# A decoder layer: batch 0's tail spread through attention, projections ahead of values, last pair and tail written out

## What was changed

1. In attention, TensorE's projection of a step stands ahead of its values.
2. Batch 0's output projection, tokens, second norm and quantization, and the weights' quantization and transposes, stand at fixed steps of groups 9 to 14. Several scalings move from DVE to ScalarE. Buffers are laid out anew; `w1`, `w2` are loaded over batch 0's values, and the biases earlier.
3. The last group is written out: its last two steps' exponentials are summed on TensorE (`last_sums`), and batch 1's output projection starts before the last values.
4. The tail is a written-out list for each engine, with three buffer sets (`SETS`) and banks `TILE_BANKS` in place of two; its first tiles stand ahead of batch 1's tokens.

```diff
-SLOTS, PAIR = 3, 2
+SLOTS, PAIR, SETS = 3, 2, 3
+        TILE_BANKS = (0, 2, 5)
+        EARLY = PAIRS - 2
 # TensorE
+            def last_sums():
+                pe.wait_ge(norm_step, 2 * (GROUPS - 2) + 1)
+                pe.wait_ge(sum_done, ADDS * (GROUPS - 1) + 2)
+                for t in range(PAIR):
+                    for h in range(2):
+                        pe.matmul(ps[AD * h:AD * (h + 1), 6], ones[:, 0:AD], e_sum[:, t, h], start=t == 0, stop=False)
+                pe.wait_ge(clip_done, LAST + 1)
+                for t in range(PAIR):
+                    for h in range(2):
+                        mm = pe.matmul(ps[AD * h:AD * (h + 1), 6], ones[:, 0:AD], e_buf[:, LAST % SLOTS, t, h], start=False, stop=t == PAIR - 1)
+                mm.then_inc(den_done, 1)
-            for u in range(LAST):
+            for u in range(LAST - STEPS + 1):
                 g, step = divmod(u, STEPS)
                 scores(u + 1)
                 if step == 1 and g:
                     sums(g - 1)
-                values_sum(u)
-                if step != 2 and g + 1 < GROUPS:
+                if step != 2:
                     n = PROJ_STEPS[step]
                     project((g + 1) // PAIRS, g + 1, (g + 1) % 2, n, PROJ_BANKS[n])
+                values_sum(u)
+                if g in (9, 10, 11, 13, 14) and step == 2:
+                    pe.wait_ge(qk_done, 3 * (g + 1) + 3)
+                if (g, step) == (9, 2):
+                    ...
+                    attended(0, 0, 7)
+                if (g, step) == (9, 3):
+                    pe.wait_ge(ot_done, 1)
+                    attended(0, 1, 7)
+                if (g, step) == (10, 2):
+                    tokens(0, 7)
+                if (g, step) == (10, 3):
+                    pe.wait_ge(ln2_step, 2)
+                    tokens(1, 7)
+                if (g, step) == (11, 2):
+                    weight_sums()
+                if g in (13, 14) and step >= 2:
+                    ff_weights(2 * (g - 13) + step - 2)
+            scores(LAST - 2)
+            pe.wait_ge(wqt_done, 4)
+            whole_tokens(0)
+            scores(LAST - 1)
+            sums(GROUPS - 2)
+            values_sum(LAST - 3)
+            scores(LAST, (0,))
+            values_sum(LAST - 2)
+            scores(LAST, (1,))
+            pe.wait_ge(norm_done, GROUPS - 1)
+            pe.wait_ge(att_lo, PAIRS + EARLY)
+            attended(1, 1, 4, range(0, EARLY))
+            last_sums()
+            values_sum(LAST - 1)
+            values_sum(LAST)
+            hidden(0)
+            pe.wait_ge(att_lo, GROUPS - 1)
+            attended(1, 1, 4, range(EARLY, PAIRS - 1))
+            hidden(1)
+            pe.wait_ge(xqt_done, 1)
+            attended(1, 0, 7, range(0, PAIRS - 1))
+            pe.wait_ge(att_lo, GROUPS)
+            attended(1, 0, 7, range(PAIRS - 1, PAIRS))
+            attended(1, 1, 4, range(PAIRS - 1, PAIRS))
+            hidden(2)
+            tokens(2, 7)
+            tokens(3, 4)
+            turned(0)
+            result(0)
+            ...
 # ScalarE, in the loop over steps
+                if (g, step) == (9, 2):
+                    attended(0, 0, 7)
+                if (g, step) == (9, 3):
+                    attended(0, 1, 7)
+                if g == 10 and step >= 2:
+                    weight_sizes(step - 2, 0)
+                    weight_sizes(step - 2, 1)
+                if (g, step) == (11, 3):
+                    weights_scaled(0)
+                if (g, step) == (12, 1):
+                    token_norms(range(BT))
+                if (g, step) == (12, 2):
+                    weights_scaled(1)
+                if (g, step) == (12, 3):
+                    weights_whole(0)
+                if (g, step) == (13, 0):
+                    squares(range(BT))
+                if (g, step) == (14, 0):
+                    weights_whole(1)
+                if (g, step) == (14, 1):
+                    token_rounded(range(0, 2))
+                ...
 # DVE, behind the last clip
+            output_base(0)
+            norm(GROUPS - 1)
+            hidden(0)
+            result_lower(GROUPS - 1)
+            hidden(1)
+            sizes(0)
+            mean_square(0)
+            sizes(1)
+            mean_square(1)
+            scale(0)
+            scale(1)
+            hidden(2)
+            whole(0)
+            token_sums(1, range(4, 6), (7, 4))
+            ...
```

More of the change, by code:

```diff
@@ L408, in _, with token_root @@
                 pool.tensor_tensor(ln_rstd[:, cols], ln_v[:, cols], half[:, cols], ALU.pow).then_inc(ln_r, 1)
-            for b in range(B):
+            def token_root(b):
                 cols = slice(BT * b, BT * (b + 1))
@@ L414, in _, with size_root, hidden_root, tile_root @@
                 pool.tensor_tensor(ln_rstd[:, cols], ln_v[:, cols], half[:, cols], ALU.pow).then_inc(ln2_r, 1)
+            def size_root(b):
+                cols = slice(BT * b, BT * (b + 1))
                 pool.wait_ge(f_var, b + 1)
                 pool.tensor_tensor(f_rms[:, cols], f_ms[:, cols], half[:, cols], ALU.pow).then_inc(f_r, 1)
-            def hidden_root(i, j):
-                pool.wait_ge(h_stat, 2 * i + 2)
+            def hidden_root(i):
+                j = i % SETS
+                pool.wait_ge(h_mean, i + 1)
                 pool.tensor_tensor(h_rms[:, j:j + 1], h_ms[:, j:j + 1], half[:, 0:1], ALU.pow).then_inc(h_r, 1)
-            def tile_root(i, j):
+            def tile_root(i):
+                j = i % SETS
                 pool.wait_ge(y3_step, 3 * i + 3)
                 pool.tensor_tensor(y_rstd[:, j:j + 1], y_var[:, j:j + 1], half[:, 0:1], ALU.pow).then_inc(y3_r, 1)
[L426 to L440, removed]
+            token_root(0)
+            size_root(0)
+            hidden_root(0)
+            hidden_root(1)
+            token_root(1)
+            hidden_root(2)
+            tile_root(0)
+            size_root(1)
+            tile_root(1)
+            hidden_root(3)
+            tile_root(2)
+            hidden_root(4)
+            tile_root(3)
+            hidden_root(5)
+            tile_root(4)
+            hidden_root(6)
+            hidden_root(7)
+            tile_root(5)
+            tile_root(6)
+            tile_root(7)
         @block.scalar
@@ L556, in _, with exps @@
                 x1_upper(g)
-            def exps(u):
+            def exps(u, tiles=range(PAIR)):
                 if u >= SLOTS:
@@ L562, in exps @@
                 act.wait_ge(m_step, 2)
-                for t in range(PAIR):
+                for t in tiles:
                     act.wait_ge(s_done, PAIR * u + t + 1)
@@ new lines, in token_norms, with squares @@
+            def token_norms(tiles):
+                for i in tiles:
+                    act.wait_ge(shift_done, i // BT + 1)
+                    act.activation(x1[:, i], x1[:, i], ACT.Identity, bias=shift[:, i:i + 1], scale=ln_rstd[:, i:i + 1]).then_inc(x2_done, 1)
+            def squares(tiles):
+                for i in tiles:
+                    act.wait_ge(x2_done, i + 1)
+                    if i >= 2:
+                        act.wait_ge(f_sq, i - 1)
+                    act.activation(sq_x[:, i % 2], x1[:, i], ACT.Square, accum_out=f_ss[:, i:i + 1]).then_inc(f_sq, 1)
@@ new lines, in token_rounded, with whole_tokens @@
+            def token_rounded(tiles):
+                for i in tiles:
+                    act.wait_ge(f_scale, 6 * (i // BT) + 6)
+                    act.wait_ge(qk_pe, 3 * (GROUPS - 1) + 1)
+                    if i >= BT:
+                        act.wait_ge(xq_done, i - BT + 1)
+                    act.activation(xq_f[:, i % BT], x1[:, i], ACT.Identity, bias=round_at, scale=f_rc[:, i:i + 1]).then_inc(xf_done, 1)
+            def whole_tokens(b):
+                act.wait_ge(xq_pe, b + 1)
+                act.activation(xq_t[:, BT * b:BT * (b + 1)], ps[:, 7].bitcast(BF16).rearrange("p (i k r) -> p i k r", i=BT, k=DK),
+                               ACT.Copy).then_inc(xqt_done, 1)
@@ L614, in ff_weights @@
[L614 to L631, removed]
-            tables(GELU_SET)
[L633 to L636, removed]
-                act.wait_ge(h_pre, i + 3)
+            tables(GELU_SET)
@@ L651, in tile @@
-                if ahead == 2:
-                    hidden(i + 2, j)
-            squares(0)
-            for n in range(2):
-                ff_weights(n)
-            attended(1, 1)
-            for n in range(2, 4):
-                ff_weights(n)
-            whole_tokens(0)
-            hidden(0, 0)
-            squares(1)
-            act.wait_ge(f_sq, TT)
-            hidden_squares(0, 0)
-            whole_tokens(1)
-            hidden(1, 1)
-            with act.Fori(0, TT // 2 - 1) as it:
-                for j in range(2):
-                    tile(2 * it + j, j)
@@ L670, in _ @@
-            for j in range(2):
-                tile(TT - 2 + j, j, 1 - j)
```

(283 more changed lines are left out.)

404 lines of the change are left out of this document (184 added, 220 removed).

## The computation

```python
y = mamba2(x)                      # chunked scan, 16 heads of 32, state 16
x1 = layernorm(x + y)
q = (x1 @ Wq), k, v = ctx @ Wkv    # 16 heads of 64, 1024 keys
a = softmax(mask(q @ k.T * 0.125)) @ v
x2 = layernorm(x1 + a @ Wo + bo)
def bitlinear(x, w, b):            # both quantized
    xn = x * rsqrt(mean(x * x) + eps)
    xq = clip(round(xn * 127 / absmax(xn))) / scale
    wq = clip(round(w / mean(abs(w))), -1, 1) * mean(abs(w))
    return xq @ wq.T + b
h = gelu(bitlinear(x2, w1, b1))    # 1024 wide
out = layernorm(x2 + bitlinear(h, w2, b2))
```

## Baseline

| what | value |
|---|---|
| median of 3 runs | 588.62 us (588.2 to 590.25) |
| profiled execution, its time and span | 589.75 us, span 588.0 us |
| TensorE (PE) busy | 520.7 us, 89% |
| VectorE (DVE) busy | 467.7 us, 80% |
| ScalarE (ACT) busy | 338.1 us, 57% |
| GpSimd (POOL) busy | 60.2 us, 10% |
| mean granted TensorE clock | 0.942 |

### Profiler output for the unedited kernel

One profiled execution on the slowest core, in us unless ns is written; L12 is line 12 of the kernel. 1 busy time (PEld: TensorE's weight loads), 2 busy tenths in 40 slices (PEclk: granted clock), 3 DMA queues, 4 the chain that ended last, 5 costly groups with the idle time before them and its releaser, 6 DMA issues.

```text
span 588.0 us, 7747 instructions
## 1 busy us (share of the span) xinstructions
PE 520.7 (89%) x2938; PEld 294.9 (50%) x2939; DVE 467.7 (80%) x614; ACT 338.1 (57%) x424; POOL 60.2 (10%) x65
## 2 busy tenths in 40 slices
PE   5798898997989999999999999999999997963563
PEld 3344676775864444544454445444544434741332
DVE  4696397875375888898889889998898899578994
ACT  1776766644035666566656666666566673164772
POOL 4000034244310000000000000000000000014111
PEclk9899899999898999999999999999999998995865
DMA  5316210002301000000000000040000001000000
GB/s 148 142 22 122 52 35 19 20 1 72 109 0 36 1 19 18 19 1 18 20 18 2 19 18 19 11 150 20 18 1 0 1 1 43 3 1 0 19 28 27
DMA packets 25652, 18.71 MB, mean 32 GB/s; under 512 B 3984, under 2 KB 24384, under 8 KB 25616
## 3 DMA queue, kind: packets, MB, share of 16 engines
q1 hardware_dynamic: 25616, 18.23, 11.0%
HBM read 16.58 MB, written 1.25 MB: 30 GB/s over the span
## 4 chain that ended last, share of the span: by engine, by line
PE 63%; DVE 16%; issue 10%; ACT 8%; POOL 1%; DMA 1%; POOLq 0%; ACTq 0%; DVEq 0%
PE ps L1321 15%; PE ps L1271 12%; PE ps L1309 9%; PE ps L1164 7%; PE ps L1359 4%; DVE e_buf L865 3%; PE ps L1253 3%; PE ps L1330 3%; PE ps L1120 2%; DVE r L892 2%; DVE r L890 2%; ACT r L579 2%; ACT r L577 1%; DVE att L898 1%; PE ps L1208 1%
## 5 line engine op out<-in xcount | busy, mean ns | idle before, releaser
L566 ACT ACTIVATE e_buf<-ps,m_bias 128x1024 f32<-128x1024 f32 x128 | 135.2, 1107 | 11.4 <-PE ps L1309 11.3
L1321 PE MATMUL ps<-e_buf,v_all 128*64 128x512 f32 x512 | 124.9, 609 | 3.2 <-DVE e_buf L865 1.7
L865 DVE TENSOR_SCALAR e_buf<-e_buf 128x2048 f32<-128x2048 f32 x64 | 78.0, 1218 | 6.9 <-ACT e_buf L566 6.8
L876 DVE TENSOR_TENSOR e_sum<-e_sum,e_buf 128x2048 f32<-128x2048 f32 x32 | 73.0, 2283 | 0.0
L1321 PEld LDWEIGHTS ps<-e_buf,v_all 128*64 128x64 f32 x512 | 32.5, 137 | 68.7 <-issue 56.0
L542 ACT ACTIVATE k_hi<-ps 128x512 fp32r<-128x512 f32 x32 | 19.2, 600 | 73.2 <-PE ps L1271 73.2
L1309 PE MATMUL ps<-q_hi,k_hi 64*128 64x512 f32 x256 | 57.9, 448 | 2.5 <-DVE xt_lo L816 1.9
L1309 PE MATMUL ps<-q_hi,k_lo 64*128 64x512 f32 x256 | 50.9, 394 | 0.0
L1309 PE MATMUL ps<-q_lo,k_hi 64*128 64x512 f32 x256 | 50.8, 393 | 0.0
L1309 PEld LDWEIGHTS ps<-q_hi,k_hi 64*128 64x128 f32 x256 | 24.2, 185 | 36.0 <-issue 32.1
L1120 PE MATMUL ps<-x_t,w_t 128*128 128x512 f32 x72 | 34.5, 624 | 4.5 <-ACT w_t L448 4.5
(11 more groups left out here) (216 smaller groups left out, 964.5 us busy)
## 6 DMA issues: line engine op xcount, KB each, us to landing
ctx_raw<-in_ctx_dram SPq DMA_DIRECT2D x8, 256.0 KB, 3.2
w_raw<-in_L_xattn_Wq_dram SPq DMA_DIRECT2D x16, 128.0 KB, 2.2
w_raw<-in_L_xattn_Wkv_dram SPq DMA_DIRECT2D x16, 128.0 KB, 2.3
x_in<-in_x_dram SPq DMA_DIRECT2D x1, 1024.0 KB, 5.5
w_rows<-in_L_attn_W_in_dram SPq DMA_DIRECT2D x2, 512.0 KB, 4.3
wv_raw<-in_L_xattn_Wkv_dram SPq DMA_DIRECT2D x1, 1024.0 KB, 10.3
cd_late<-ac_dram SPq DMA_DIRECT2D x4, 256.0 KB, 8.3
x<-in_x_dram SPq DMA_DIRECT2D x1, 1024.0 KB, 5.3
```

What stands on the lines that cost most here:

```text
L566: act.activation(e_buf[:, u % SLOTS, t], ps[:, 2 * t:2 * t + 2], ACT.Exp, bias=m_bias[:, col:col + 1], scale=AD ** -0.5).then_inc(e_done, 1)
L865: dve.tensor_scalar(e, e, E_LO, E_HI, ALU.max, ALU.min).then_inc(clip_done, 1)
L876: dve.tensor_tensor(e_sum[:], e_sum[:], e_buf[:, u % SLOTS], ALU.add).then_inc(sum_done, 1)
L1321: mm = pe.matmul(ps[AD * h:AD * (h + 1), 4 + g % 2], v_all[:, JT * b + jt, p * P + AD * h:p * P + AD * (h + 1)], e_buf[:, u % SLOTS, t, h] ...
```

## On the chip

The kernel now needs 2.9% less time.

The changed kernel takes 571.97 us (median of 4 runs, 570.19 to 572.75) against 588.58 us before (588.2 to 590.25). The ratio of the means is 0.9708, with a 95% interval of 0.9678 to 0.9738: faster by 2.9%, 16.6 us. The profiled execution took 572.39 us, its span is 570.7 us.

What follows compares the result with a forecast made beforehand. TensorE was taken to bound attention and DVE, nearly, the tile loop. Attention ending near 510 us, then from 511 DVE's 44 and 12, a 4 us wait and 5 to 7 for the end gave 577 to 579; forecast 578 us, range 569 to 586.

Steps and rivals of the forecast that it cites:

- The main cause: Behind attention: hidden tile 0 starts as attention ends; before, the first hidden tile started at 523.93 us, after everything of both batches.
- TensorE pays for what moves into attention: In attention: moved output matmuls (12.74 us), token transposes (about 2), weight transposes (3.6) and BF16 token transposes (0.6), together 19 us.
- The 3 us for stalls: In attention: 3 us added because DVE has only 4 us in 40 free for the inserted work.
- The last group: End of attention: loses serial additions (2.29 us, fold 1.24) and delaying absolute sums, gains 18 early output matmuls (4.8 us): about even.
- attention would end near 510 us: End of attention: the last values end near 510 us instead of about 487.
- The order of projections and values is worth nothing: In attention: projections ahead of values change the order on an engine without holes, so given no gain.
- the stalls that the forecast feared: In attention: inserted ScalarE and DVE pieces delay exponentials and clips in six pairs by 1.5 us each; slower 0.05.
- A third buffer set hardly raises the rate: In the tile loop: DVE nearly bounds it, 17.44 of 20 us busy, about 5.7 us a tile, so little gain.
- DVE's work in the tail: Behind attention: eight tiles at 5.3 to 5.7 us (44), plus about 12 us for batch 1's tokens and output bases.
- The waits and the end: In the tail: DVE waits about 4 us for TensorE; the last tile's chain and store add 5 to 7 us.
- The terms behind 511 us: Behind attention: DVE's 44 and 12 us, a wait of 4 and an end of 5 to 7, giving a 577 to 579 us span.

## Afterwards

### Why the prediction was right in direction and 6 us too careful

The forecast was 578 us, 10.6 us less than before, with 569 to 586 as the range. Measured were 571.97 us, 16.6 us less. The step that was mis-sized is the work of DVE behind attention; the steps inside attention missed too, but there the misses cancelled.

**The main cause was named rightly.** It was that the first hidden tile would start as attention ends, in place of after a serial preparation of tokens and weights. DVE takes it up 1.0 us behind the last values where it was 37.4 us. The main cause of the gain is this preparation, which no longer stands between the two: with batch 0's token preparation and the weights' scaling, rounding and transposing put back behind attention, and nothing else undone, the kernel took 586.3 us, 14.3 us more than the changed kernel, and the first tile came 14.1 us later. With the tokens alone put back it took 576.3 us. The rest of the stretch that vanished is output projection and tokens; they are paid inside attention or behind the first tile.

The 14.3 us are not a share of the 16.6. Parts put back one at a time cost 14.3, 5.6, 4.0 and 0.8 us, 24.7 in all, so they overlap: what one part brings depends on the others. All that is left of the change without the early preparation is worth 2.0 us (586.3 beside 588.3). The written-out tail by itself, and the work that the change takes off DVE (busy 453.9 us in place of 467.7, ScalarE 356.4 in place of 338.1), were not undone alone.

**That TensorE pays for what moves into attention was right, its size was not.** Batch 0's output matmuls lengthened their group by 11.38 us, and no stall came on top. The forecast had 19 us for all that moves; measured were 11.4 for the output, 1.2 for the tokens' transposes, 0.5 for the weight sums, 2.2 for the weights' transposes and 0.6 for the whole tokens, 15.9 us. The piece of the chain with 16 transposes in 0.91 us was two calls and was counted as one. The output's 12.74 us were read where TensorE had just waited 3.79 us for a fold, and the first 3.2 us after it had half the granted clock. Busy time by window of the kernel before (us, busy time of PE, PEld, DVE, ACT and POOL, clock, DMA share, GB/s):

```profile
492.80:496.00 3.20, 3.20 (x8) 2.55 (x9) 3.13 (x5) 1.23 (x2) 0.00 (x0) 0.50 0.00 0
...
499.00:502.00 3.00, 3.00 (x15) 2.48 (x14) 3.00 (x4) 0.69 (x1) 0.00 (x0) 1.00 0.23 85
```

Eight matmuls took 3.2 us at the level of 1.2 GHz and fifteen took 3.0 us at that of 2.4 GHz. In attention the clock stands at 1.00 and the same 48 matmuls take 11.37 us.

**The 3 us for stalls did not come.** From 411 to 494 us, where the inserted work stands, TensorE is busy for 82.74 of 83 us, although from 440 to 480 DVE stands at 38.31 and ScalarE at 34.47 of 40 us.

**The last group was judged about even in time, and is; but its path to the last values grew.** With DVE's additions and the later output matmuls put back the kernel took 572.8 us. From the once-a-group sum two before the end to the last values it took 35.9 us in place of 28.1. Of these 7.8 us, 1.7 belong to the weights' and whole tokens' transposes counted above; the other 6.1 are the last group's own, where the forecast put nothing ahead of the last values.

**That attention would end near 510 us came out, at 509.1, by misses that cancelled.** The forecast had 19 for what moves, 3 for stalls and 0 for the last group; measured were 15.9, next to nothing and 6.1. That this step fits within 1 us is luck and no support for its terms.

**"The order of projections and values is worth nothing" was right alone and wrong in this change.** In the kernel before, the new order alone gave 588.59 us beside 588.46. With the old order put back into the changed kernel it took 576.0 us, 4.0 more: the stretch of attention with the inserted work took 153.2 us in place of 150.2, ScalarE waited longer for projections (13.5 us in place of 3.8, from 411 to 494 us), and TensorE waited for clips that came late behind the inserted ScalarE and DVE work. So the stalls that the forecast feared came with the old order, 3 us of them. The step failed because two parts of the change were priced one by one.

**"A third buffer set hardly raises the rate" was right, but its worth was missed.** With two sets the kernel took 577.6 us, 5.6 more. Tiles 3 to 6 came within 1.1 us of the same times, so the rate does not hang on the third set. It pays at the end: with two sets DVE stood idle for 1.89, 1.31 and 2.61 us in the last three tiles, since tile 7's scale had to wait until tile 5's had been used. Whether the large buffers are needed for this, or only a third column for the scales, was not tested.

**DVE's work in the tail was set too high, and this is nearly all of the miss of 6 us.** The sum had 44 us for eight tiles and 12 for batch 1's tokens and the output bases, 56 in all; from taking up the first hidden tile on DVE was busy for 50.3. The waits and the end, with 9 to 11 us in the sum, measured 10.3. One part of the miss can be named: applying the norm and the first half of the rounding for four tiles took DVE 0.41 and 0.35 us each in the kernel before, 3.0 us, and the change gives both to ScalarE. How the rest splits between tiles and tokens was not settled; the durations of neighbouring small operations overlap.

Two small slips stand beside it. The terms behind 511 us (44, 12, 4, and 5 to 7) add up to 576 to 578, not 577 to 579. And they add up to a span, which is 1.7 us shorter than the time that was forecast with the same number (570.7 and 572.39 us in the profiled execution). Set right, these terms give about 579 us, so 1 us of the miss was hidden by this.

### What to carry to other kernels

These are lessons of one kernel. Work that only waits for its place in the program is worth trying beside the stage that another engine bounds, even where the bounding engine pays for its part in full: here 16 us of TensorE work were paid inside attention, and the series of small steps on ScalarE and DVE that came with them left TensorE 0.26 us of holes in 83. Before filling the last slack of ScalarE and DVE, give the bounding engine something independent to do ahead of the instruction that needs them; an order that was worth nothing with slack was worth 4 us without. A further buffer set in a loop that is bound by one engine is to be judged by the last tiles too, and not by the period alone. And two profiles are best lined up at a point ahead of the edit: here they differed there by up to 3.7 us, as much as some of the effects.

### What the hardware showed that was not expected

A DVE operation on 128x4 elements, which took 0.17 us the other time that it ran (L1017 at 517.38 us), took 2.20 us in the kernel before. GpSimd was adding 128x1024 elements at the time. GpSimd's timeline and DVE's, of the kernel before:

```profile
530.73 2.34 POOL L433 TENSOR_TENSOR x<-x,b_sb 128x1024 f32<-128x1024 f32 x1
```

```profile
530.89 2.20 DVE L1017 TENSOR_SCALAR fs<-fs 128x4 f32<-128x4 f32 x1
...
536.69 0.20 DVE L1028 TENSOR_SCALAR fs<-fs 128x1 f32<-128x1 f32 x1
```

DVE's operation begins 0.16 us after GpSimd's and ends at 533.09, GpSimd's at 533.07. The Trainium skill, in "SBUF — State Buffer", section "Who interferes with whom", describes the second of DVE's port pairs as shared with GpSimd under an exclusive lock: when a DVE instruction uses both pairs, whoever comes second blocks for the whole instruction of the other. The trace agrees for this one. DVE's 128x1 operations were not held up during GpSimd's second such addition, at 535.72 to 538.07: the one at 536.69 took 0.20 us. The two cases are one instance each, and what sets them apart was not tested. The held-up operation lay on the chain that ended last. The change gave the additions to DVE, where one takes 1.22 us; what that alone is worth was not run.

Of the same number of elements, DVE's clip of 128x2048 takes 1.22 us and its addition 2.28 us in both kernels. The Trainium skill, in "VectorE: DVE Perf Modes", section "Mode 2×_2P — use both read ports for one tensor", says that an operation with one tensor and a scalar may read it over both ports and an addition of two tensors may not; the two durations agree with that. The last addition and fold, 3.5 us in series on DVE, stand against 3.6 us of matmuls in their place (1.87 and 1.72 us).
